# Random features: the mix turned over into four column strips, with transposes back and sixteen steps per group; ternary network: the rounding of the input rows moved to GpSimd

## The chip, the core and the metric

The kernel runs on one core of a Trainium2 chip. The metric is the device time of one execution in microseconds (us). Three runs of the kernel before took 4124.1, 4130.9 and 4137.6 us, median 4130.9.

## The reference, cut to what matters

The program is a small network over 32 sequences of 114 tokens (37 from an image, 77 of text) with 256 features, in float32: tokens, attention by random features, three stages with experts, three softmax attentions, a recurrence, a ternary network. The change touches two of these. In the attention by random features, with 16 heads of 16 features and 128 random directions per head:

```
phi(t)  = concat(cos(t @ Wr + br), sin(t @ Wr + br)) / sqrt(128)
pair    = phi(q) @ phi(k).T                    # 114 x 114, for each head and sequence
out     = (pair @ v) / (sum of pair over keys + 1e-6)
x       = x + concat(heads of out) @ Wp.T + bp
```

In the ternary network each normalized row is put on an integer grid by its largest absolute value (x * grid, rounded), multiplied with ternary weights (gate and up), gated with silu, rounded again by row, and multiplied with a third ternary matrix.

## The kernel before

Both stages work through eight groups of four sequences (456 columns). Each engine has its own instruction list; semaphores hold one back until another has passed a point. A product reads its weights and its streamed operand from SBUF and writes a bank of PSUM, and VectorE or ScalarE copies it out.

**Random features.** A group passes through 16 heads. For head h TensorE's list holds, in this order (`group`): the angles of head h + 2 (two products on row strips of 32 features, into `pp`), the mix of head h - 2 (`mix`), the pairs of head h (`pairs`, eight products into `pa`), and at most one step. VectorE takes the angles down to one turn (`rff_rounded`, `rff_less`), copies the pairs to SBUF (`keep_pair`) and reads some steps; ScalarE makes the cosines and sines (three activations per head) and reads the others.

The steps belong to neighbouring groups: z0 and z1 transpose the normalized rows of the next group, q, k and v are its projections, o0 and o1 transpose this stage's output of the group before, y0 and y1 are its last product, which is added to the residual. A group has 12 of them, in its heads 0 to 11 in the order of `ORDER`; all write one bank (`rff_px`), so each waits until the one before has been read (`step_done`). z and o, q and k are read by ScalarE, one head later; v and y by VectorE, two heads later.

The mix multiplies, for each of four sequences, the pairs (stationary, 114x114) with v and a column of ones (streamed, 17 columns), and so has tokens on the partitions. After every fourth head VectorE copies the bank `rff_pg` to `rff_mixed` (`keep_mix`); after the last quartet it divides by the sums for all 16 heads at once (`divide`), which frees o0.

**Ternary network.** For each group VectorE normalizes the rows and works out their grid (`measure`, `round_rows`), during the tiles j = 0 and 1 of the group before. ScalarE rounds them (`round_rows`, four activations of 114x256) in tile j = 2, behind the silu and ahead of the rounding of the inner rows (`round_inner`); TensorE transposes them (`features`) and ScalarE copies the result out (`bit_xt`), after which TensorE may turn the inner tile, since both use the bank `bit_pi`.

Of the kernel before, what the change touches and what calls it, by code (L numbers as in the profile page):

```python
# [19 lines left out]
ALU = mybir.AluOpType  # L20
# [3 lines left out]
P = 128  # L24
# [5 lines left out]
T = CLS + NTXT  # L30
# [313 lines left out]

ROWS = 32


# [16 lines left out]
def random_feature_attention(c, a):  # L364
# [11 lines left out]
    with ExitStack() as st:  # L376
# [16 lines left out]
        pair = c.sb(st, "rff_pair", [P, 2, N])  # L393
        mixed = c.sb(st, "rff_mixed", [P, H, G, DH + 1])
        inverse = c.sb(st, "rff_inverse", [P, H, G])
        o = c.sb(st, "rff_o", [P, 2, G, D])
# [6 lines left out]
        (w_in, wr_in, cleared, fixed, prep_s, z_ready, step_sum, step_done, angle_sum, less_ready,  # L403
         size_ready, waves_ready, pair_sum, pair_ready, mix_sum, mix_ready, o_ready, link_s) = c.sems(
            "w_in wr_in cleared fixed prep z_ready step_sum step_done angle_sum less_ready "
            "size_ready waves_ready pair_sum pair_ready mix_sum mix_ready o_ready link", "rff")

# [4 lines left out]

        def carried(part, h):

            if h < len(ORDER) and ORDER[h] in steps(part):
                return [(ORDER[h], steps(part).index(ORDER[h]))]
            return []

        with nc.Block() as block:
# [17 lines left out]
            def _(pe):  # L437
# [3 lines left out]
                def step(x, g, q, count, alone=False):  # L441
# [8 lines left out]
                    if x == "z0":  # L450
                        pe.wait_ge(z_ready, g + 1)
                    if x == "o0":
                        pe.wait_ge(o_ready, g + 1)
                    if x[0] in "zo":
                        src = z if x[0] == "z" else o[:, q]
# [39 lines left out]
                def mix(g, parity, h):  # L495
                    pe.wait_ge(pair_ready, H * g + h + 3)
                    if h % 4 == 0:
                        pe.wait_ge(mix_ready, 4 * g + h // 4 + 1)
                    for j in range(G):
                        at = (DH + 1) * (G * (h % 4) + j)  # L500
                        last = pe.matmul(pg[:T, 0, at:at + DH + 1], pair[:T, h % 2, j * T:(j + 1) * T],  # L501
                                         v1[:T, parity, j, h, :], start=True, stop=True)
                    last.then_inc(mix_sum, 1)

                def group(g, q, part):
                    pe.wait_ge(step_done, first_step(g, part))
                    for h in range(H):
                        if h + 2 < H:
                            angles(g, q, h + 2)
                        elif part != "last":  # L510
# [6 lines left out]
                        for x, count in carried(part, h):  # L517
                            step(x, g - 1 if x in LAST else g + 1, 1 - q, first_step(g, part) + count)

# [12 lines left out]
                for h in (H - 2, H - 1):  # L532
                    mix(NG - 1, 1, h)
                for count, x in enumerate(LAST):
                    step(x, NG - 1, 1, BEFORE_LAST + count)

            @block.scalar
            def _(act):
                act.sem_inc(waves_ready, 4)

                def read(x, g, q, count, px=steps_bank):
# [9 lines left out]
                    act.activation(dst, px[:, 0, :N], ACT.Copy).then_inc(step_done, 1)  # L551

                def group(g, q, part):
                    for h in range(H):
                        r = H * g + h
                        act.wait_ge(less_ready, r + 1)
                        act.activation(size[:, h % 2], less[:, h % 4], ACT.Abs, bias=br[:, h:h + 1],  # L557
                                       scale=-1.0).then_inc(size_ready, 1)
                        act.wait_ge(pair_sum, r + 1)
                        act.activation(sines[:, h % 2], less[:, h % 4], ACT.Sin, bias=brs[:, h:h + 1],  # L560
                                       scale=-TAU_IN)
                        act.wait_ge(size_ready, r + 1)
                        act.activation(cosines[:, h % 2], size[:, h % 2], ACT.Sin, bias=quarter[:, 0:1],  # L563
                                       scale=-TAU_IN).then_inc(waves_ready, 1)
                        if h:
                            for x, count in carried(part, h - 1):
                                read(x, g - 1 if x in LAST else g + 1, 1 - q, first_step(g, part) + count)

# [6 lines left out]
                group(NG - 1, 1, "last")  # L575
                for count, x in enumerate(LAST):
                    read(x, NG - 1, 1, BEFORE_LAST + count)

            @block.vector
            def _(dve):  # L580
                normalize(dve, c, z, 0).then_inc(z_ready, 1)
                dve.memset(v1[:, :, :, :, DH:DH + 1], 1.0)
                dve.memset(quarter[:], math.pi / 2)
                prep = Link(dve, prep_s)
# [10 lines left out]
                dve.sem_inc(pair_ready, 2)  # L595
                dve.sem_inc(mix_ready, 1)

                def read(link, x, g, parity, count, px=steps_bank):

                    if x[0] not in "vy":  # L600
# [21 lines left out]

                def keep_mix(g, q):
                    dve.wait_ge(mix_sum, H * g + 4 * q + 3 + 3)
                    dve.tensor_copy(mixed[:T, 4 * q:4 * q + 4].rearrange("p h j d -> p (h j d)"),
                                    pg[:T, 0, :4 * G * (DH + 1)]).then_inc(mix_ready, 1)

                def divide(link, g, parity):
                    dve.wait_ge(mix_ready, 4 * g + 5)
                    link.after(dve.tensor_scalar(inverse[:T], mixed[:T, :, :, DH], 1e-6 * RFF, None, ALU.add))  # L630
                    link.after(dve.reciprocal(inverse[:T], inverse[:T]))
                    dve.tensor_tensor(o[:T, parity].rearrange("p j (h d) -> p h j d", h=H), mixed[:T, :, :, 0:DH],
                                      inverse[:T].unsqueeze(3).to_broadcast([T, H, G, DH]), ALU.mult)\
                       .then_inc(o_ready, 1)

                def group(link, g, q, part):
                    if part == "first":
                        normalize(dve, c, z, g + 1).then_inc(z_ready, 1)
                    for h in range(H):
# [10 lines left out]
                        elif part != "first":  # L650
                            keep_pair(r - 2, H - 2 + h)
                        if h % 4 == 2 and h >= 6:
                            keep_mix(g, h // 4 - 1)
                        if h >= 2:
                            for x, count in carried(part, h - 2):
                                read(link, x, g - 1 if x in LAST else g + 1, 1 - q, first_step(g, part) + count)
# [4 lines left out]
                        if h == 2 and part != "first":  # L661
                            keep_mix(g - 1, H // 4 - 1)
                            divide(link, g - 1, 1 - q)

# [6 lines left out]
                group(link, NG - 1, 1, "last")  # L671
                for h in (H - 2, H - 1):
                    keep_pair(H * (NG - 1) + h, h)
                keep_mix(NG - 1, H // 4 - 1)
                divide(link, NG - 1, 1)
                for count, x in enumerate(LAST):
                    read(link, x, NG - 1, 1, BEFORE_LAST + count)

# [1977 lines left out]
def ternary_network(c, w):  # L2656
# [9 lines left out]
    with ExitStack() as st:  # L2666
# [26 lines left out]
        with nc.Block() as block:  # L2693
# [72 lines left out]
            def _(act):  # L2766
# [3 lines left out]

                def round_rows(g):
                    act.wait_ge(grid_ready, g + 1)
                    for j in range(G):
                        last = act.activation(zr[:T, j, :], z[:T, j, :], ACT.Identity,
                                              bias=shift[:T, 0:1], scale=grid[:T, j:j + 1])
                    last.then_inc(x_ready, 1)

                def features(g):
# [23 lines left out]
                def group(g, final):  # L2802
                    for j in range(G):
# [11 lines left out]

                round_rows(0)
# [4 lines left out]
                group(NG - 1, True)  # L2821

            @block.vector
# [196 lines left out]
```

## Time and profile before

| | |
|---|---|
| median of three runs | 4130.9 us |
| profiled execution, and its span | 4132.17 us, 4130.6 us |
| TensorE busy | 3320.3 us, 80% of the span |
| VectorE, ScalarE, GpSimd busy | 2768.9, 1738.3, 696.7 us |
| random features, first to last products of pairs | 145.1 to 730.3 us |
| ternary network, first rounding to last copy-out | 2801.5 to 3008.8 us |

The profile shows one execution. Busy time is counted per engine; in the lists in order of time a row gives its start, its length, the engine, the line of the kernel, the operation, what it writes and reads, and how many instructions of the kind follow each other, with the idle time ahead of it and what ended that in brackets. A float32 product has two records, so four products are "x8". Products overlap: the distance from one start to the next is what a product costs the list, its own length is more.

### The profile page before, as it was taken

To read this page: it belongs to the slowest core of one execution; us is meant where nothing else is said; L and a number is where in the kernel's file an instruction comes from. 1 tells how busy PE (TensorE), PEld (TensorE's weight loads), DVE (VectorE), ACT (ScalarE), POOL (GpSimd) and SP (SyncE) were. 2 spreads that over 40 slices of the span, in tenths; PEclk is the share of its full clock that TensorE was granted. 3 is DMA by queue.
4 is the path that set the end of the run, shared out by engine and by line. 5 is a ranking of instruction groups with operands and counts; after the bars stand their busy time and mean duration, and the time that the engine had idled before them with its cause. 6 is when DMAs were issued, how large, how long until landed. Compare 5 with 4: busy or idle time off the path is not lost. (4 is left out here: it accounts for less than half of the span.)

```text
span 4130.6 us, 71063 instructions
## 1 busy us (share of the span) xinstructions
PE 3320.3 (80%) x27382; PEld 2533.9 (61%) x27382; DVE 2768.9 (67%) x5034; ACT 1738.3 (42%) x2409; POOL 696.7 (17%) x511
## 2 busy tenths in 40 slices
PE   7899999538856997997794898975678888636997
PEld 4577777538854775766572555544546666536996
DVE  2677776437755775676665878776769888775553
ACT  0576675124423554553002343435646555402442
POOL 0000000144442000001002555450011000011010
PEclk9999998569987998998897999998989999857998
DMA  2000000145621000000001000000000000000001
GB/s 68 14 1 1 1 1 1 59 155 197 199 94 28 2 2 9 2 2 21 1 0 41 1 1 0 0 1 0 0 11 2 2 2 2 1 0 26 10 5 37
DMA packets 47156, 103.08 MB, mean 25 GB/s; under 512 B 12809, under 2 KB 31993, under 8 KB 40697
## 3 DMA queue, kind: packets, MB, share of 16 engines
q1 hardware_dynamic: 38926, 83.94, 6.1%
q0 software_dynamic: 7904, 13.29, 1.1%
q8 instruction: 167, 2.74, 0.3%
q10 hardware_dynamic: 88, 2.52, 0.2%
q14 instruction: 71, 0.58, 0.0%
HBM read 80.69 MB, written 19.01 MB: 24 GB/s over the span
## 5 line engine op out<-in xcount | busy, mean ns | idle before, releaser
L2390 POOL TENSOR_TENSOR gla_taken<-gla_state,gla_qt 128x456 f32<-128x456 f32 x256 | 278.5, 1100 | 276.1 <-DVE gla_state L2621 191.9
L2621 DVE TENSOR_TENSOR_SCAN gla_state<-gla_at,gla_ps 128x460 f32<-128x460 f32 x256 | 267.5, 1094 | 27.8 <-DVE gla_rows L2577 8.0
L2458 PE MATMUL gla_po<-gla_taken,gla_place 128*128 128x456 f32 x512 | 240.1, 552 | 0.0
L2449 PEld LDWEIGHTS gla_ps<-ident,gla_wide 115*128 115x128 f32 x1024 | 115.9, 143 | 152.8 <-issue 84.1
L491 PE MATMUL rff_pa<-rff_cosines 128*114 128x114 f32 x1024 | 200.2, 278 | 4.9 <-ACT rff_cosines L563 4.9
L2039 PE MATMUL top_py<-top_w,top_zt 128*114 x768 | 180.1, 397 | 23.1 <-DVE top_w L2055 23.1
L1318 PE MATMUL xmoe_py<-xmoe_w,xmoe_inner 128*114 128x256 f32 x1536 | 192.5, 281 | 1.2 <-DVE xmoe_inner L1346 1.2
L1318 PEld LDWEIGHTS xmoe_py<-xmoe_w,xmoe_inner 128*114 128x114 f32 x1536 | 189.2, 176 | 4.9 <-issue 1.2
L557 ACT ACTIVATE rff_size<-rff_less,rff_br 128x912 f32<-128x912 f32 x128 | 134.4, 1050 | 137.2 <-DVE rff_less L646 136.4
L491 PE MATMUL rff_pa<-rff_sines 128*114 128x114 f32 x1024 | 190.8, 269 | 0.0
L2449 PE MATMUL gla_ps<-ident,gla_wide 115*128 115x115 f32 x1024 | 148.7, 268 | 50.2 <-DVE gla_state L2621 43.7
L1346 DVE TENSOR_TENSOR xmoe_inner<-xmoe_inner 128x912 fp32r<-128x912 f32 x64 | 70.9, 1108 | 174.9 <-ACT xmoe_inner L1336 174.9
L1043 PE MATMUL blocks_ph<-blocks_xt,blocks_w 128*128 128x256 f32 x1056 | 145.3, 302 | 48.4 <-DVE blocks_xt L1124 34.6
L1306 PE MATMUL xmoe_ph<-xmoe_zt,xmoe_w 128*128 (+1 forms) x768 | 170.7, 371 | 12.9 <-POOL xmoe_w L1292 12.9
L2039 PEld LDWEIGHTS top_py<-top_w,top_zt 128*114 128x114 f32 x768 | 136.8, 178 | 66.1 <-issue 23.2
L644 DVE TENSOR_SCALAR rff_rounded<-rff_pp,rff_br 128x912 f32<-128x912 f32 x128 | 148.8, 1163 | 39.7 <-PE rff_pp L481 39.1
L1043 PEld LDWEIGHTS blocks_ph<-blocks_xt,blocks_w 128*128 128x128 f32 x1056 | 141.1, 210 | 52.2 <-issue 49.6
L160 ACT ACT_TABLE_LOAD x7 | 9.0, 1283 | 381.1 <-PEq L96 367.6
L501 PEld LDWEIGHTS rff_pg<-rff_v,rff_pair 114*114 114x114 f32 x1024 | 114.9, 183 | 85.2 <-issue 61.9
L2065 DVE SCALAR_TENSOR_TENSOR resid<-top_py,top_share,resid 114x256 f32<-114x256 f32 x256 | 112.2, 480 | 70.4 <-PE top_py L2039 61.1
L1306 PEld LDWEIGHTS xmoe_ph<-xmoe_zt,xmoe_w 128*128 128x128 f32 x768 | 141.2, 190 | 26.1 <-POOL xmoe_w L1292 13.7
L1749 ACT ACTIVATE diff_pt<-diff_pp 114x456 f32<-114x456 f32 x256 | 128.0, 549 | 68.2 <-PE diff_pp L1616 66.1
(591 smaller groups left out, 8693.7 us busy)
## 6 DMA issues: line engine op xcount, KB each, us to landing
blocks_w<-in_top_w SPq DMA_DIRECT2D x44, 1024.0 KB, 6.7
top_xd<-first_zero SPq DMA_DIRECT2D x1, 5632.0 KB, 18.4
blocks_x<-top_xd SPq DMA_DIRECT2D x22, 256.0 KB, 4.3
top_yd<-blocks_y POOLq DMA_DIRECT2D x22, 256.0 KB, 4.2
xmoe_w<-in_xmoe_w SPq DMA_DIRECT2D x16, 256.0 KB, 2.8
out<-resid SPq DMA_DIRECT2D x1, 3648.0 KB
patches<-in_patches SPq DMA_DIRECT2D x8, 444.0 KB, 3.3
blocks_b<-in_top_b SPq DMA_DIRECT2D x22, 128.0 KB, 3.6
```

The source lines that it names most:

```text
L491: last = pe.matmul(pa[:T, h % 2, t], waves[:, h % 2, 1, t], waves[:, h % 2, 0, t], start=n == 0, stop=n == 1)
L557: act.activation(size[:, h % 2], less[:, h % 4], ACT.Abs, bias=br[:, h:h + 1], scale=-1.0).then_inc(size_ready, 1)
L644: link.after(dve.tensor_scalar(rounded[:, h % 2], angle, br[:, h:h + 1], ROUND, ALU.add, ALU.add))
L1043: last = pe.matmul(ph[:, n, f % 2 * S:(f % 2 + 1) * S], w1[v][:, u, m, f * P:(f + 1) * P], xts[z][:, u, m, :], start=m == 0 and (v, z) == ...
L1306: last = pe.matmul(ph[:, nf * u + f, :N], w1[x][:, v, k, f * P:(f + 1) * P], r.zt[y][:, k, bass.ds(N * (2 * q + u), N)], start=k == 0 and ...
L1318: last = pe.matmul(py[:T, 2 * u + j // 2, j % 2 * D:(j % 2 + 1) * D], inners[x][:, u, f, j * T:(j + 1) * T], w2[y][:, v, f, :], start=f == ...
L1749: act.activation(pt[:T, n % 2, 4 * x:4 * x + 4, :].rearrange("p x t -> p (x t)"), pp[:T, x % 2, :N], ACT.Copy).then_inc(kept, 1)
L2039: last = pe.matmul(py[:T, 2 * (n % 4) + j, :], r.zt[x][:, k, b * T:(b + 1) * T], parts[y][:, k, bass.ds(2 * D * e, 2 * D)], start=k == 0 a ...
L2390: pool.tensor_tensor(taken[:, w % 4], state[:, w % 4, :, 1:], qt[:, q, w // DH], ALU.mult).then_inc(taken_ready, 1)
L2449: last = pe.transpose(ps[:, w % 4, j * L:(j + 1) * L], wide[:L, w % 4, j, :], c.ident[:L, :L])
L2458: pe.matmul(po[:, m, :N], place[:, e, :], taken[:, w % 4].rearrange("p j t -> p (j t)"), start=e == 0, stop=e == DH - 1).then_inc(o_sum, 1)
L2621: dve.tensor_tensor_scan(state[:, w % 4].rearrange("p j t -> p (j t)"), at[:, q, w // DH].rearrange("p j t -> p (j t)"), ps[:, w % 4, :G * ...
```

## The change

In the random features the mix is turned over: v with the ones, padded with zeros to 32 columns, is the stationary operand, and the pairs are streamed. The four sequences go to four strips of 32 output partitions (`ROWS * j`), the four heads of a quartet to four stretches of 114 columns. ScalarE, not VectorE, copies the full bank out (`keep_mix`), and a new kind of step, m0 to m3, transposes it back with four transposes; VectorE then divides that quartet (`read`, x of "m"). The steps are now 16 per group, one in each head, after the table `SLOTS`: m0 to m2 are of the group itself, m3 and o, y of the group before. `carried` reads that table; `NEXT` and `LAST` are as they were. The separate semaphores for o and the wait at a group's start are gone.

In the ternary network the rounding of the input rows is done by GpSimd in a list of its own, as a multiplication and an addition of the rounding constant.

```diff
+SLOTS = ("z0", "z1", "q0", "m3", "q1", "k0", "k1", "m0", "o0", "o1", "v0", "m1", "v1", "y0", "y1", "m2")
+def slot_steps():
+    plan, count = {}, len(NEXT)
+    for g in range(NG):
+        for h, x in enumerate(SLOTS):
+            of = g + 1 if x in NEXT else g - 1 if x in LAST or x == "m3" else g
+            if 0 <= of < NG:
+                plan[g, h] = x, of, count
+                count += 1
+    return plan, count
...
-        v1 = c.sb(st, "rff_v1", [P, 2, G, H, DH + 1])
+        v1 = c.sb(st, "rff_v1", [P, 2, G, H, ROWS])
...
+                    if x[0] == "m":
+                        pe.wait_ge(mix_kept, 4 * g + k + 1)
+                        for n in range(4):
+                            last = pe.transpose(px[:T, 0, n * P:(n + 1) * P], mixed[:, n * T:(n + 1) * T], c.ident[:])
...
-                        at = (DH + 1) * (G * (h % 4) + j)
-                        last = pe.matmul(pg[:T, 0, at:at + DH + 1], pair[:T, h % 2, j * T:(j + 1) * T],
-                                         v1[:T, parity, j, h, :], start=True, stop=True)
+                        last = pe.matmul(pg[ROWS * j:ROWS * (j + 1), 0, h % 4 * T:(h % 4 + 1) * T],
+                                         v1[:T, parity, j, h, :], pair[:T, h % 2, j * T:(j + 1) * T],
+                                         start=True, stop=True)
...
-                    pe.wait_ge(step_done, first_step(g, part))
...
+                def keep_mix(g, n):
+                    act.wait_ge(mix_sum, H * g + 4 * n + 3 + 3)
+                    act.activation(mixed[:], pg[:, 0, :N], ACT.Copy).then_inc(mix_kept, 1)
...
+                        if h % 4 == 2 and h >= 6:
+                            keep_mix(g, h // 4 - 1)
+                        if h == 2 and part != "first":
+                            keep_mix(g - 1, H // 4 - 1)
...
+                    if x[0] == "m":
+                        dve.wait_ge(step_sum, count + 1)
+                        turned = px[:T, 0, :].rearrange("p (h j d) -> p h j d", h=4, j=G)
+                        link.after(dve.tensor_scalar(inverse[:T], turned[:, :, :, DH], 1e-6 * RFF, None, ALU.add))
+                        link.after(dve.reciprocal(inverse[:T], inverse[:T]))
+                        dve.tensor_tensor(o[:T, parity].rearrange("p j (h d) -> p h j d", h=H)[:, 4 * k:4 * k + 4],
+                                          turned[:, :, :, 0:DH],
+                                          inverse[:T].unsqueeze(3).to_broadcast([T, 4, G, DH]), ALU.mult)\
+                           .then_inc(step_done, 1)
+                        return
...
-                def round_rows(g):
-                    act.wait_ge(grid_ready, g + 1)
...
-                        if j == 2 and not final:
-                            round_rows(g + 1)
...
+            @block.gpsimd
+            def _(pool):
+                def round_rows(g):
+                    pool.wait_ge(grid_ready, g + 1)
+                    for j in range(G):
+                        last = pool.tensor_scalar(zr[:T, j, :], z[:T, j, :], grid[:T, j:j + 1], ROUND,
+                                                  ALU.mult, ALU.add)
+                    last.then_inc(x_ready, 1)
```

How the lists move. TensorE, around a mix in a middle group before, with the step o0 (`rff_o`) behind the pairs of the head ahead:

```order
L457 MATMUL rff_px<-ident,rff_o 128x114 x4
L481 MATMUL rff_pp<-rff_qt,rff_wrq 128x456
L481 MATMUL rff_pp<-rff_kt,rff_wrk 128x456
L501 MATMUL rff_pg<-rff_v,rff_pair 114x17 x4
L491 MATMUL rff_pa<-rff_cosines 114x114
L491 MATMUL rff_pa<-rff_sines 114x114
```

and after, behind the new step m1 (`rff_mixed`):

```order
L469 MATMUL rff_px<-ident,rff_mixed 114x128 x4
L497 MATMUL rff_pp<-rff_qt,rff_wrq 128x456
L497 MATMUL rff_pp<-rff_kt,rff_wrk 128x456
L516 MATMUL rff_pg<-rff_pair,rff_v 32x114 x4
L507 MATMUL rff_pa<-rff_cosines 114x114
L507 MATMUL rff_pa<-rff_sines 114x114
```

The mix keeps its place and its four instructions, with other shapes; the step is one that wasn't there.

VectorE at the turn of a group, before: y1 read into the residual, its statistics, one normalization of a later group, the next head, and the copy of a quartet.

```order
L611 TENSOR_TENSOR resid<-rff_px,resid 114x256 x2
L115 MEMSET rff_six 1x1
L117 BN_STATS rff_six<-resid 114x6 x4
L119 MEMSET rff_six 1x1
L121 BN_AGGR rff_six<-rff_six 114x2 x4
L123 MEMSET rff_six 1x1
L125 COPY moments<-rff_six 114x2 x4
L257 TENSOR_SCALAR rff_z<-resid,moments,rstd 114x256
L644 TENSOR_SCALAR rff_rounded<-rff_pp,rff_br 128x912
L646 SCALAR_TENSOR_TENSOR rff_less<-rff_rounded,rff_pp 128x912
L621 COPY rff_pair<-rff_pa 114x456
L625 COPY rff_mixed<-rff_pg 114x272
```

VectorE at the turn of a group, after: behind y1 and its statistics the next head, and then the read of m2 (three instructions).

```order
L117 BN_STATS rff_six<-resid 114x6 x4
L119 MEMSET rff_six 1x1
L121 BN_AGGR rff_six<-rff_six 114x2 x4
L123 MEMSET rff_six 1x1
L125 COPY moments<-rff_six 114x2 x4
L665 TENSOR_SCALAR rff_rounded<-rff_pp,rff_br 128x912
L667 SCALAR_TENSOR_TENSOR rff_less<-rff_rounded,rff_pp 128x912
L655 COPY rff_pair<-rff_pa 114x456
L630 TENSOR_SCALAR rff_inverse<-rff_px 114x16
L631 RECIPROCAL rff_inverse<-rff_inverse 114x16
L632 TENSOR_TENSOR rff_o<-rff_px,rff_inverse 114x4x4x16
```

y1 has moved from the end of a group's steps to head 14, so its read is in head 0 of the next group; the read of m2 stands between it and the step z0, which shares the bank.

ScalarE in the tile j = 2 of the ternary network, before (silu, rounding of the next group's rows, rounding of the inner rows, copies out of the two transpositions):

```order
L2788 ACTIVATE bit_swish<-bit_pg,bit_back 114x1024
L2772 REGISTER_ALU
L2774 ACTIVATE bit_zr<-bit_z,bit_shift,bit_grid 114x256 x4
L2793 ACTIVATE bit_ir<-bit_inner,bit_shift,bit_igrid 114x1024
L2780 ACTIVATE bit_xt<-bit_pi,bit_shift 128x912
L2799 ACTIVATE bit_it<-bit_pi,bit_shift 128x912
```

and after:

```order
L2796 ACTIVATE bit_swish<-bit_pg,bit_back 114x1024
L2801 ACTIVATE bit_ir<-bit_inner,bit_shift,bit_igrid 114x1024
L2787 REGISTER_ALU
L2788 ACTIVATE bit_xt<-bit_pi,bit_shift 128x912
L2807 ACTIVATE bit_it<-bit_pi,bit_shift 128x912
```

The four activations have left this list; nothing else in it moves. GpSimd's list has 32 of them, four for each group.

## Rows read from the trace of the kernel before

**Rows 1.** Windows view of one group: length; PE, PEld, DVE, ACT, POOL busy; PEclk.

```profile
361.80:435.00 73.20, 73.20 (x518) 53.70 (x517) 54.31 (x81) 50.07 (x57) 0.00 (x0) 1.00 0.00 1
```

**Rows 2.** In order of time, TensorE, heads without a step: start, length, instruction.

```profile
421.13 0.65 PE L481 MATMUL rff_pp<-rff_qt,rff_wrq 32*128 32x456 f32 x1
...
422.10 0.97 PE L501 MATMUL rff_pg<-rff_v,rff_pair 114*114 114x17 f32 x8
422.92 0.43 PE L491 MATMUL rff_pa<-rff_cosines 128*114 128x114 f32 x2
...
425.64 0.97 PE L501 MATMUL rff_pg<-rff_v,rff_pair 114*114 114x17 f32 x8
426.62 0.45 PE L491 MATMUL rff_pa<-rff_cosines 128*114 128x114 f32 x2
```

**Rows 3.** In order of time, all engines, ternary network, tile j = 2.

```profile
2875.12 0.17 DVE L2856 RECIPROCAL bit_grid<-bit_size 114x4 f32<-114x4 f32 x1
...
2877.22 2.06 ACT L2774 ACTIVATE bit_zr<-bit_z,bit_shift,bit_grid 114x256 f32<-114x256 f32 x4
...
2878.07 0.15 DVE L2880 RECIPROCAL bit_igrid<-bit_isize 114x1 f32<-114x1 f32 x1
...
2879.18 1.23 ACT L2793 ACTIVATE bit_ir<-bit_inner,bit_shift,bit_igrid 114x1024 f32<-114x1024 f32 x1
2879.33 1.00 PE L2705 MATMUL bit_pi<-ident,bit_zr 114*128 114x114 f32 x8 [1.74 <-ACT bit_zr L2774]
...
2881.53 1.28 PE L2731 MATMUL bit_pi<-ident,bit_ir 114*128 114x114 f32 x8 [1.20 <-ACT bit_xt L2780]
```

**Rows 4.** In order of time, TensorE, attention of the ternary weights, column strips.

```profile
1450.63 0.40 PE L1631 MATMUL tern_po<-tern_pt,tern_vz 114*32 114x114 f32 x8
1450.85 0.38 PE L1636 MATMUL tern_po<-tern_pt,tern_one 114*32 114x114 f32 x8
...
1452.02 0.38 PE L1636 MATMUL tern_po<-tern_pt,tern_one 114*32 114x114 f32 x8
1452.33 0.61 PE L1580 MATMUL tern_px<-ident,tern_o 114*128 114x114 f32 x4
```

**Rows 5.** The same, three transposes back (L1645).

```profile
1453.55 0.49 PE L1645 MATMUL tern_po<-ident,tern_mixed 128*114 128x128 f32 x3
1453.88 0.55 PE L1580 MATMUL tern_px<-ident,tern_o 114*128 114x114 f32 x4
```

**Rows 6.** By line: VectorE's division and ScalarE's copy in that attention.

```profile
L1840 DVE TENSOR_TENSOR tern_o<-tern_po,tern_inverse x32: 423/424/426, 1303.2 to 1575.6; 114x256 f32<-114x256 f32 x32
L1726 ACT ACTIVATE tern_mixed<-tern_po x32: 457/457/460, 1300.1 to 1573.0; 128x342 f32<-128x342 f32 x32
```

**Rows 7.** In order of time, VectorE at the turn of a group.

```profile
344.27 0.75 DVE L611 TENSOR_TENSOR resid<-rff_px,resid 114x256 f32<-114x256 f32 x2 [2.12 <-PE rff_px L472]
...
347.67 1.16 DVE L644 TENSOR_SCALAR rff_rounded<-rff_pp,rff_br 128x912 f32<-128x912 f32 x1
...
350.43 0.43 DVE L625 COPY rff_mixed<-rff_pg 114x272 f32<-114x272 f32 x1
```

**Rows 8.** In order of time, TensorE in the last group; then windows.

```profile
665.93 0.45 PE L491 MATMUL rff_pa<-rff_cosines 128*114 128x114 f32 x2 [0.73 <-ACT rff_cosines L563]
...
667.00:697.00 30.00, 30.00 (x131) 23.57 (x129) 13.97 (x16) 13.93 (x15) 0.00 (x0) 0.50 0.00 1
```

**Rows 9.** Groups of instructions, GpSimd: line, shapes, count; busy, mean ns; idle before.

```profile
L1534 POOL TENSOR_TENSOR tern_km<-tern_kt,tern_own 128x912 f32<-128x912 f32 x16 | 27.3, 1709 | 231.7 <-ACT tern_kt L1718 231.7
...
L769 POOL COPY top_zr<-top_z 114x1024 f32 x8 | 8.3, 1040 | 658.1 <-DVE top_z L249 658.1
```

**Rows 10.** In order of time, ScalarE, the rounding in three groups.

```profile
2902.25 2.06 ACT L2774 ACTIVATE bit_zr<-bit_z,bit_shift,bit_grid 114x256 f32<-114x256 f32 x4
...
2928.08 2.06 ACT L2774 ACTIVATE bit_zr<-bit_z,bit_shift,bit_grid 114x256 f32<-114x256 f32 x4
...
2951.44 2.06 ACT L2774 ACTIVATE bit_zr<-bit_z,bit_shift,bit_grid 114x256 f32<-114x256 f32 x4
```

More of the change, by code:

```diff
@@ L345 @@
 ROWS = 32
+SLOTS = ("z0", "z1", "q0", "m3", "q1", "k0", "k1", "m0", "o0", "o1", "v0", "m1", "v1", "y0", "y1", "m2")
[8 more added lines that the diff above has]
+    return plan, count
+SLOT_PLAN, AFTER_SLOTS = slot_steps()
 def query_block(s):
@@ L393, in random_feature_attention @@
         pair = c.sb(st, "rff_pair", [P, 2, N])
-        mixed = c.sb(st, "rff_mixed", [P, H, G, DH + 1])
-        inverse = c.sb(st, "rff_inverse", [P, H, G])
+        mixed = c.sb(st, "rff_mixed", [P, N])
+        inverse = c.sb(st, "rff_inverse", [P, 4, G])
         o = c.sb(st, "rff_o", [P, 2, G, D])
@@ L411, in bank_of, with carried @@
             return steps_bank if n == SPREAD - 1 else pp[:, n:n + 1]
[L413 to L417, printed above, removed]
+        def carried(g, h):
+            return [SLOT_PLAN[g, h]] if (g, h) in SLOT_PLAN else []
         with nc.Block() as block:
@@ L496, in mix @@
                     pe.wait_ge(pair_ready, H * g + h + 3)
-                    if h % 4 == 0:
-                        pe.wait_ge(mix_ready, 4 * g + h // 4 + 1)
+                    if h % 4 == 0 and 4 * g + h // 4:
+                        pe.wait_ge(mix_kept, 4 * g + h // 4)
                     for j in range(G):
-                        at = (DH + 1) * (G * (h % 4) + j)
-                        last = pe.matmul(pg[:T, 0, at:at + DH + 1], pair[:T, h % 2, j * T:(j + 1) * T],
-                                         v1[:T, parity, j, h, :], start=True, stop=True)
+                        last = pe.matmul(pg[ROWS * j:ROWS * (j + 1), 0, h % 4 * T:(h % 4 + 1) * T],
+                                         v1[:T, parity, j, h, :], pair[:T, h % 2, j * T:(j + 1) * T],
+                                         start=True, stop=True)
                     last.then_inc(mix_sum, 1)
                 def group(g, q, part):
-                    pe.wait_ge(step_done, first_step(g, part))
                     for h in range(H):
@@ L516, in group @@
                         pairs(H * g + h, h)
-                        for x, count in carried(part, h):
-                            step(x, g - 1 if x in LAST else g + 1, 1 - q, first_step(g, part) + count)
+                        for x, of, count in carried(g, h):
+                            step(x, of, of % 2, count)
                 for count, x in enumerate(NEXT):
@@ L533, in _ @@
                     mix(NG - 1, 1, h)
-                for count, x in enumerate(LAST):
-                    step(x, NG - 1, 1, BEFORE_LAST + count)
+                for count, x in enumerate(("m3",) + LAST):
+                    step(x, NG - 1, 1, AFTER_SLOTS + count)
             @block.scalar
@@ L565, in group @@
                         if h:
-                            for x, count in carried(part, h - 1):
-                                read(x, g - 1 if x in LAST else g + 1, 1 - q, first_step(g, part) + count)
+                            for x, of, count in carried(g, h - 1):
+                                read(x, of, of % 2, count)
                 for count, x in enumerate(NEXT):
@@ L575, in _ @@
                 group(NG - 1, 1, "last")
-                for count, x in enumerate(LAST):
-                    read(x, NG - 1, 1, BEFORE_LAST + count)
+                keep_mix(NG - 1, H // 4 - 1)
+                for count, x in enumerate(("m3",) + LAST):
+                    read(x, NG - 1, 1, AFTER_SLOTS + count)
             @block.vector
@@ L582, in _ @@
                 dve.memset(v1[:, :, :, :, DH:DH + 1], 1.0)
+                dve.memset(v1[:, :, :, :, DH + 1:ROWS], 0.0)
                 dve.memset(quarter[:], math.pi / 2)
@@ L595, in _ @@
                 dve.sem_inc(pair_ready, 2)
[L596 removed]
                 def read(link, x, g, parity, count, px=steps_bank):
[L600 removed]
+                    if x[0] not in "vym":
                         return
                     k = int(x[1])
+                    if x[0] == "m":
[8 more added lines that the diff above has]
+                        return
                     pair_of = (2 * k, 2 * k + 1)
@@ L621, in keep_pair @@
                     dve.tensor_copy(pair[:T, h % 2, :], pa[:T, h % 2, :N]).then_inc(pair_ready, 1)
[L623 to L634, printed above, removed]
                 def group(link, g, q, part):
@@ L651, in group @@
                             keep_pair(r - 2, H - 2 + h)
[L652 to L656, printed above, removed]
+                        for x, of, count in carried(g if h >= 2 else g - 1, (h - 2) % H):
+                            read(link, x, of, of % 2, count)
                         if h >= H - G and g + 2 < NG:
@@ L660, in group @@
                                 last.then_inc(z_ready, 1)
-                        if h == 2 and part != "first":
-                            keep_mix(g - 1, H // 4 - 1)
-                            divide(link, g - 1, 1 - q)
                 link = Link(dve, link_s)
@@ L672, in _ @@
                 for h in (H - 2, H - 1):
+                    for x, of, count in carried(NG - 1, h):
+                        read(link, x, of, of % 2, count)
                     keep_pair(H * (NG - 1) + h, h)
[L674 to L677, printed above, removed]
+                for count, x in enumerate(("m3",) + LAST):
+                    read(link, x, NG - 1, 1, AFTER_SLOTS + count)
 class Routing:
@@ L2769, in _ @@
                 act.wait_ge(ready, 1)
-                def round_rows(g):
-                    act.wait_ge(grid_ready, g + 1)
[L2773 to L2776, printed above, removed]
                 def features(g):
@@ L2821, in _ @@
                 group(NG - 1, True)
+            @block.gpsimd
[6 more added lines that the diff above has]
+                    last.then_inc(x_ready, 1)
+                for g in range(NG):
+                    round_rows(g)
             @block.vector
```

9 lines of the change are left out of this document (3 added, 6 removed).

## Prediction

> **What bounds the kernel now.** I looked first at the stretch of the random features (145 to 735 us, eight groups of 16 heads) in the view of windows. In one whole group of 73.2 us TensorE is busy all the time at full clock, VectorE 54.3 us and ScalarE 50.1 us [rows 1]. So here TensorE's list is the time, and an instruction that leaves it is worth its own length until another engine is late. Then I read that list in order of time. A head without a step takes 3.54 us (from mix to mix, 422.10 to 425.64), made of angles (421.13 to 422.10, 0.97), mix, and pairs (the remaining 1.75) [rows 2]. The mix is four products with 17 streamed columns each, eight records, and it holds the list for 0.82 us in one head and 0.98 in the next [rows 2]; it streams almost nothing, its time is eight weight loads of 114 columns. The chain of waits shows only the last stage of the program and is of no use for this change.
>
> In the ternary network (2801 to 3009 us) no engine is full. There I read one group in order of time: VectorE has the grid ready at 2875.29 (0.17 after its start), ScalarE gets to the rounding only at 2877.22 and is at it until 2879.18, TensorE waits 1.74 us for it, transposes, and waits 1.20 us more for the copy-out, so that it turns the next tile at 2881.53 [rows 3]. Which wait ends last here: ScalarE's own order (rounding ahead of the inner tile and of the copy-out).
>
> **The mix.** Removed: eight records of 0.82 us or more. Added: four products of 32 output columns on four column strips, each streaming 114 columns. The trace has this very shape in the attention of the ternary weights (114x114 streamed, 32 columns, four strips): the first set of eight records holds the list 0.22 us (1450.63 to 1450.85), and the last one until the next full-width product 0.31 (1452.02 to 1452.33) [rows 4]. A single set per head is both first and last: I take 0.22 + (0.31 - 0.195) = 0.33 us, where 0.195 is the pitch inside (seven sets from 1450.63 to 1452.02 are 1.39 us, the first of them 0.22). Bounds: 0.22 (leaving costs nothing) and 0.6 (entry and exit each cost what a set's records last beyond the pitch, 0.40 - 0.195). So a head gains 0.82 - 0.33 = 0.49 us, between 0.22 and 0.76 (0.98 - 0.22). Over 128 heads: 63 us, between 28 and 97.
>
> One rule speaks against this. By the Trainium skill, "TensorEngine Tiling (Array Packing)", section Key Properties, a change of the tiling mode, unlike a change of the tile, drains the engine. A head would now go through three modes (row strips for the angles, column strips, the full width), one change more than before. If each change waited for the whole tail of what runs, the price by rows 4 would be the 0.40 us that a set's records last less the pitch of 0.195, some 0.2 us at entry and again at exit: a mix of 0.6 us instead of 0.33. The trace shows 0.115 at an exit and no change without strips to compare an entry with; this is rival F below.
>
> **The transposes back.** Added: 32 steps (four quartets of heads in eight groups), each with four transposes of 128 rows. Three of them hold the list from 1453.55 to 1453.88, 0.33 us [rows 5], so four are 0.44; upper bound 0.65, where a step outlasts like the record (0.49 for three). That is 14 us (up to 21) back on TensorE. Net on TensorE: -49 us, or about 6 of 73 in a group, down to 67.
>
> **What lies beside it.** VectorE loses four copies and one long divide per group and gets four reads of the transposed bank: one multiply of 114x256 at 0.424 us [rows 6] and two small operations on 16 columns; I take 0.9 us for all three (twice the multiply), 3.6 a group. Even with nothing taken off, 54.3 + 3.6 = 57.9 stays under 67. ScalarE gets four copies of a bank; 342 columns are 0.457 us [rows 6], so 456 are about 0.6: 2.4 a group, 52.5 in all. Neither becomes the bound on average. What is queued behind the new waits: ScalarE's copy waits for the fourth mix of a quartet ahead of the sines of a head; TensorE still has pairs, a step, angles and a mix to do (1.75 + 0.44 + 0.97 + 0.33 = 3.5 us) before it needs those cosines, and ScalarE needs about 0.6 for the copy and two activations; so it is covered. The next quartet's first mix waits for the same copy, with 1.75 us of pairs in front.
>
> The one tight place is the turn of a group. There VectorE reads y1, takes the statistics (344.27 to 347.67, 3.40 us with one normalization of about 0.33 that the new order has elsewhere, so 3.07), does one head (2.76, 347.67 to 350.43) [rows 7], and reads m2: 3.07 + 2.76 + 0.9 = 6.73 us after y1. TensorE comes to z0, which now waits for that read, after two heads of 3.05 and m2: 6.54 us. I take 0.5 us of waiting (the second head can be late too) at each of six turns: 3 us, bounds 0 and 10. In the last group, where no next group's steps pad the list, a head of 3.05 on TensorE is no longer than VectorE's 2.76 plus its reads; I take 2 us lost there.
>
> **The clock in the last group.** There TensorE waited 0.73 us for the cosines at 665.9, and from 667 to 697 the granted clock was 0.50, the lower of its two levels, though the engine had no idle time [rows 8]. Those 30 us held 15 us of work at full clock. With a shorter and denser mix the stretch can be shorter; nothing in the trace decides it. Bounds 15 gained and nothing gained; I take 8.
>
> **Ternary network.** Moved: 32 roundings from ScalarE to GpSimd, which does nothing else there. GpSimd has no such operation in this trace. The nearest rows: a copy of 1024 columns, one input, 1.04 us, and a product of 912 columns, two inputs, 1.71 us [rows 9]. Scaled to 256 columns they are 0.26 and 0.48; since a short instruction isn't shorter in proportion, I add 0.2 and estimate 0.45 to 0.7 each. Four take 1.8 to 2.8 us from 2875.29, so they end between 2877.1 and 2878.1; TensorE waited until 2879.33. Then ScalarE's inner rounding waits only for its own grid, ready at 2878.22 (2878.07 + 0.15), instead of starting at 2879.18, and copy-out and turn follow 0.96 us earlier [rows 3]. Seven groups: 6.7 us. If a rounding took 1.0 us on GpSimd the gain would be nil, at 1.5 us each a group would lose 2 us (14 in all). A group in which the clock fell after these waits takes 25.83 us (2902.25 to 2928.08), one in which it didn't 23.36 (2928.08 to 2951.44) [rows 10]; TensorE's waits here shrink from 2.94 to about 2 us, so I count 3 us for one or two falls that don't come (0 to 15). The first group's rounding is the same length either way. Together 10 us, bounds -14 and 22.
>
> **Sum.** Against the profiled execution's 4132.2 us (span 4130.6 and 1.6 around it; the median of the runs, 4130.9, is 1.3 less): -63 + 14 + 3 + 2 - 8 - 10 = -62, so 4070 us. The forecast is given as 4070 for the median too; 1.3 us is nothing beside the bounds.
>
> **The rivals.**
> - *A: as above*, 4070, own range 4045 to 4095. Chance 0.62.
> - *B: the steps' chain takes over.* Sixteen steps share one bank, and each waits for the read of the one before. If TensorE waits half of VectorE's new reads and of y1 with its statistics in each group, (3.6 + 3.07) / 2 = 3.3 us, eight groups give 27 us back: 4097. For it: VectorE's order puts each read behind two long operations. Against: in the group of rows 1 TensorE had no wait with 12 steps of the same kind. Chance 0.13.
> - *C: the strips don't run together*, and a mix stays at 0.82 us. Then 14 us are added and 10 gained elsewhere: 4136, no change. Against it stand rows 4, the same shape. Chance 0.03.
> - *D: slower.* Place: the turn of the group. If the new wait at z0 does there what the 0.73 us did in the last group, and the low clock holds as long (15 us each time [rows 8]), then seven turns cost 105 us: 4175. It decides from the fifth turn on, since 5 x 15 is more than the 62. For it: the wait is nearly as long as the one in rows 8. Against it: the list between is denser now. Chance 0.06.
> - *E: GpSimd is slow* (1.5 us a rounding): the ternary network loses 14 instead of gaining 10, 4094. For it: no row has the operation; against it, both rows of rows 9 would have to be off by a factor of two. Chance 0.08.
> - *F: each change of strips costs a full tail*: a mix of 0.6 us, so 128 x 0.27 = 35 us less gain, 4105. For it: the head changes modes every microsecond, the attention only every few; against it, the exit of rows 4 at 0.115. Chance 0.08.
>
> A, B, E and F are faster, 0.91; C is within 0.3% (12 us, about what a measurement of this kernel can tell from no change), 0.03; D is slower, 0.06. The range from 4035 to 4115 takes in A, B, E and F, and leaves out C, D and the upper end of the mix's gain.
>
> **What would show it.** Right: a head without a full step of about 3.5 us that now includes a transposition, or a mix of 0.3 to 0.4 us between angles and pairs; a group of about 67 us with TensorE busy and the clock at 1.00; the rounding on GpSimd under 0.75 us and ScalarE's inner rounding right behind VectorE's grid. Wrong: a mix of 0.6 us or more (F, C); waits of TensorE for VectorE's read of a bank in most heads (B); a granted clock of 0.50 over tens of us at the turns of the groups (D); TensorE still waiting over 1.7 us for the rounded rows (E).

## The result, and the profile after

The changed kernel takes 4076.6 us (median of four runs, 4073.6 to 4082.0), the kernel before beside it 4134.3 us (four runs): ratio 0.986, 95% interval 0.9836 to 0.9883. The forecast was 4070, range 4035 to 4115. The profiled execution has a span of 4072.0 us, against 4130.6.

Where the time went is read by stages. VectorE starts each stage's normalization with one instruction on `rstd`; the distances between these starts are the stages' lengths, here in us, each from one profile:

| kernel | random features | recurrence | ternary network | other stages together |
|---|---|---|---|---|
| before | 641.4 | 580.4 | 237.8 | 2671.0 |
| after | 592.9 | 587.1 | 226.3 | 2665.7 |
| change | -48.5 | +6.7 | -11.5 | -5.3 |

(The last column is the span less the three others.) In this profile the first two z0 are 63.7 us apart, with the granted clock at 0.80 from 150 to 160 us; in three later profiles of the same random features it is 1.00 there, and the two are 60.7 us apart. So 3 us of this profile's 592.9 are the clock at the start. The two stages that were changed give 60 us; the recurrence, whose code is the same, takes 7 back.

One whole group of the random features in the windows view (length; PE, PEld, DVE, ACT, POOL busy; PEclk, where PEld are TensorE's weight loads and PEclk is the granted clock), from z0 to z0, before and then after. The window of [rows 1] is 0.4 us short of a whole group:

```profile
361.79:435.40 73.61, 73.61 (x522) 54.11 (x521) 54.72 (x81) 50.48 (x57) 0.00 (x0) 1.00 0.00 1
...
349.21:418.30 69.09, 68.00 (x536) 45.29 (x537) 53.78 (x86) 51.91 (x61) 0.00 (x0) 1.00 0.00 1
```

A group is 4.5 us shorter, but TensorE is no longer busy all the time: 1.09 us are idle. In order of time on TensorE (start, length, instruction), a head with the step m1 and, further down, one without a step, against [rows 2, 5]:

```profile
391.79 0.40 PE L516 MATMUL rff_pg<-rff_pair,rff_v 114*32 114x114 f32 x8
392.12 0.45 PE L507 MATMUL rff_pa<-rff_cosines 128*114 128x114 f32 x2
...
393.81 0.60 PE L469 MATMUL rff_px<-ident,rff_mixed 128*114 128x128 f32 x4
394.34 0.65 PE L497 MATMUL rff_pp<-rff_qt,rff_wrq 32*128 32x456 f32 x1
...
622.88 0.45 PE L507 MATMUL rff_pa<-rff_cosines 128*114 128x114 f32 x2
...
624.66 0.65 PE L497 MATMUL rff_pp<-rff_qt,rff_wrq 32*128 32x456 f32 x1
```

The mix holds the list from 391.79 to 392.12: 0.33 us, where it held it for 0.82 or more. From the pairs to the next angles are 2.22 us with the step (392.12 to 394.34) and 1.78 without (622.88 to 624.66): its four transposes cost 0.44.

The idle time is at the turn of the group, all engines in order of time, against [rows 7]:

```profile
410.79 0.65 PE L497 MATMUL rff_pp<-rff_qt,rff_wrq 32*128 32x456 f32 x1
...
411.09 0.37 PE L488 MATMUL rff_px<-rff_bp,ones 1*114 1x256 f32 x1
...
411.50 0.76 DVE L645 TENSOR_TENSOR resid<-rff_px,resid 114x256 f32<-114x256 f32 x2 [2.06 <-PE rff_px L488]
...
414.57 1.17 DVE L665 TENSOR_SCALAR rff_rounded<-rff_pp,rff_br 128x912 f32<-128x912 f32 x1
...
417.33 0.17 DVE L630 TENSOR_SCALAR rff_inverse<-rff_px 114x16 f32<-114x16 f32 x1
417.53 0.25 DVE L631 RECIPROCAL rff_inverse<-rff_inverse 114x16 f32<-114x16 f32 x1
417.82 0.42 DVE L632 TENSOR_TENSOR rff_o<-rff_px,rff_inverse 114x256 f32<-114x256 f32 x1
...
418.30 0.61 PE L473 MATMUL rff_px<-ident,rff_z 114*128 114x114 f32 x4 [0.85 <-DVE rff_o L632]
```

VectorE reads y1, takes 3.07 us with its statistics (411.50 to 414.57), does one head, and ends m2's read at 418.24; TensorE's z0 has been waiting 0.85 us. This wait is at five of the six middle turns, with 0.85 us each time. About 0.25 us more is lost for cosines in the head behind it.

The ternary network, tile j = 2, all engines, against [rows 3]:

```profile
2800.26 0.17 DVE L2874 RECIPROCAL bit_grid<-bit_size 114x4 f32<-114x4 f32 x1
2800.52 1.85 POOL L2834 TENSOR_SCALAR bit_zr<-bit_z,bit_grid 114x256 f32<-114x256 f32 x4 [23.66 <-DVE bit_grid L2874]
...
2802.56 0.94 PE L2720 MATMUL bit_pi<-ident,bit_zr 114*128 114x114 f32 x8
2803.21 0.15 DVE L2898 RECIPROCAL bit_igrid<-bit_isize 114x1 f32<-114x1 f32 x1
2803.40 1.24 ACT L2801 ACTIVATE bit_ir<-bit_inner,bit_shift,bit_igrid 114x1024 f32<-114x1024 f32 x1 [0.95 <-DVE bit_igrid L2898]
2804.54 1.00 ACT L2788 ACTIVATE bit_xt<-bit_pi,bit_shift 128x912 bf16<-128x912 f32 x1
...
2805.69 1.29 PE L2746 MATMUL bit_pi<-ident,bit_ir 114*128 114x114 f32 x8 [2.18 <-ACT bit_xt L2788]
```

GpSimd rounds four rows in 1.85 us, 0.48 for each. GpSimd is done at 2802.37, and TensorE's products on the rounded rows start at 2802.56 without a wait; ScalarE starts the inner rounding right behind VectorE's grid, and the turn comes 5.43 us after the grid starts; before it was 6.41 (2875.12 to 2881.53).

The last group of the random features in the windows view, after:

```profile
620.00:640.00 20.00, 17.97 (x163) 12.73 (x163) 19.26 (x38) 14.84 (x16) 0.00 (x0) 1.00 0.01 2
640.00:680.00 40.00, 39.99 (x344) 27.81 (x340) 30.30 (x47) 31.20 (x35) 0.00 (x0) 1.00 0.01 1
```

TensorE waits 2 us here, and the clock stays at 1.00; the 30 us at 0.50 of [rows 8] are not there.

### The profile page after: what moved, and what is told of

It reads as the page before. It is cut to its first block and busy times, and to the rows that moved or that the text cites. A ratio compares the mean times of both kernels' runs of the same rounds, so it can differ in the third digit from the quotient of the medians.

```text
span 4072.0 us, 71407 instructions
## 1 busy us (share of the span) xinstructions
PE 3256.3 (80%) x27510; PEld 2450.9 (60%) x27510; DVE 2763.3 (68%) x5075; ACT 1734.8 (43%) x2409; POOL 712.6 (18%) x543
## 3 DMA queue, kind: packets, MB, share of 16 engines
q10 hardware_dynamic: 88, 2.52, 0.2%
## 5 line engine op out<-in xcount | busy, mean ns | idle before, releaser
L507 PEld LDWEIGHTS rff_pa<-rff_cosines 128*114 128x114 f32 x1024 | 144.4, 181 | 31.3 <-issue 21.3
```

Of the source, the lines that this page charges most:

```text
L507: last = pe.matmul(pa[:T, h % 2, t], waves[:, h % 2, 1, t], waves[:, h % 2, 0, t], start=n == 0, stop=n == 1)
```

## The experiments

**Each part alone.** `only_tern` is the kernel before with GpSimd's rounding; `only_rff` the changed kernel with the rounding back on ScalarE (part of its edit):

```diff
+                        if j == 2 and not final:
+                            round_rows(g + 1)
                         round_inner(r, j)
...
-            @block.gpsimd
```

> The kernel before with only the rounding moved to GpSimd. Theory: the parts add up, so the ternary network takes 11 to 12 us less than before (237.8 to about 226) and the rest is as before; total 4134 - 11 = 4123. The random features still have the long stretch at the low clock in the last group (about 30 us at 0.50 from some 667 us on). Rival (the ternary gain of 11.5 in the one profile is mostly chance, falls of the clock that happen to be fewer): only the 0.96 us of the seven groups, 6.7 us, total 4127.

> The changed kernel with the rounding of the ternary rows back on ScalarE. Theory: first to last pairs of the random features 535 us (before 585), total 4134 - 48 = 4086. In the last group the clock stays at 1.00 until the tail. Rival (the last group's fall of the clock comes and goes by chance): the fall is there again, the stretch is some 15 us longer, total about 4100.

`only_tern`: 4123.0 us, ratio 0.998 (0.9968 to 0.9991), network 226.1 us, and the clock at 0.50 from 670 to 690 as before. `only_rff`: 4082.8 us, ratio 0.9885 (0.9867 to 0.9903), network 235.3, first to last pairs 531.7 us, the clock at 1.00 up to the tail. The last group in the windows view, `only_tern` and then `only_rff`:

```profile
670.00:690.00 20.00, 20.00 (x88) 15.83 (x84) 9.04 (x10) 8.28 (x9) 0.00 (x0) 0.50 0.00 0
...
640.00:675.00 35.00, 35.00 (x294) 24.13 (x292) 25.91 (x34) 28.99 (x33) 0.00 (x0) 1.00 0.00 1
```

Both as the theory had it: the parts add up, and the last group's gain goes with the change of the random features, not with chance. The total of `only_tern` alone doesn't exclude its rival, since 0.9991 is 4128 us; the network's length does: 222 to 227 us in all eight profiles with a single rounding on GpSimd, 235 to 239 in the three with ScalarE's.

**All on one strip.**

```diff
-                        last = pe.matmul(pg[ROWS * j:ROWS * (j + 1), 0, h % 4 * T:(h % 4 + 1) * T],
+                        last = pe.matmul(pg[:ROWS, 0, h % 4 * T:(h % 4 + 1) * T],
...
+                dve.memset(pg[:, 0, :], 0.0)
```

> The changed kernel with the four products of a mix all on output partitions 0 to 31, so that nothing can run side by side; the results of three sequences in four are left out. Theory (the gain comes from four strips side by side): a mix holds TensorE's list at least 4 x 0.195 = 0.78 us instead of 0.33, so 128 x 0.45 = 58 us are lost and the total is about 4135, as before the change. Rival (the gain comes from streaming pairs against a 32-column weight, with shorter weight loads, whatever the strips): the mix stays near 0.35 us, total 4077 as the changed kernel.

4135.4 us, ratio 1.0016 (1.0004 to 1.0028). TensorE in order of time, one mix:

```profile
393.25 0.97 PE L516 MATMUL rff_pg<-rff_pair,rff_v 114*32 114x114 f32 x8
394.16 0.45 PE L507 MATMUL rff_pa<-rff_cosines 128*114 128x114 f32 x2
```

0.91 us instead of 0.33, the same eight records. Turning the mix over by itself gains nothing (0.82 to 0.98 before); four strips side by side are the whole of the gain. The random features take 654.9 us, 13.5 more than before the change, because the transposes back are paid all the same. On one strip the four products also write one and the same place, which wasn't taken apart; but products of pairs, which write four different places, follow each other at 0.20 us too (392.41, 392.61 and so on after the change), so four would take 0.80 for that reason alone.

**y ahead of v1.**

```diff
-SLOTS = (... "v0", "m1", "v1", "y0", "y1", "m2")
+SLOTS = (... "v0", "m1", "y0", "y1", "v1", "m2")
```

> The changed kernel with y0, y1 ahead of v1 in the table of slots (v0, m1, y0, y1, v1, m2). Theory (z0 waits at the group's turn because VectorE reads y1 with its statistics one head ahead of m2's read): with y1 a head earlier VectorE is at m2's read 9.9 us after y1, TensorE at z0 after 10.6, so the wait of 0.85 us and the 0.25 behind it go at six turns: 6.6 us less, 4070. Rival (VectorE's 3 us of y1 and its statistics only move the wait a head ahead, to the pairs or to v1): waits of the same sum appear at head 15, total 4077 or more.

4065.6 us, ratio 0.9842 (0.9824 to 0.986). The windows view of one group, z0 to z0:

```profile
346.76:414.47 67.71, 67.71 (x539) 45.30 (x538) 53.71 (x86) 52.01 (x62) 0.00 (x0) 1.00 0.00 1
```

TensorE is busy throughout, no z0 has a wait, and a group is 1.38 us shorter than after the change. So the turn cost 1.4 us, not the 1.1 that stand idle, and it didn't move a head ahead. The other 0.3 is overlap: a z0 that waits starts when the products before it have ended, while here it starts 0.16 us ahead of that (414.47, and the last product of pairs lasts from 414.27 to 414.63), and the second wait of a turn breaks the overlap once more. The last group gains too: its waits for cosines are 0.24 us instead of 2. It was run again beside the changed kernel:

> The changed kernel once more, beside late_v1_again on the same chip and against the same runs of before. Theory and rival alike: about 0.986 of before, 4077.

> late_v1 once more. Theory (the 9.4 us that its one profile shows from the first to the last pairs are there in every run): 9 us under after_again, about 4067. Rival (those are chance of one execution): within 3 us of after_again.

4081.5 us, ratio 0.9869 (0.9854 to 0.9884), against 4067.3 us, 0.983 (0.9816 to 0.9843). The intervals don't meet: this order beats both kernels. First to last pairs are 9.5 us shorter (531.8 and 522.3): 6.5 of it up to the last z0, as the theory had it for the turns, and 3 in the last group.

**Transposes twice.**

```diff
-                        for n in range(4):
+                        for n in (0, 1, 2, 3, 0, 1, 2, 3):
                             last = pe.transpose(px[:T, 0, n * P:(n + 1) * P], mixed[:, n * T:(n + 1) * T], c.ident[:])
```

> The changed kernel with each m step's four transposes issued twice (the second set writes the same again). Theory (TensorE's list is the time, and a step's four transposes cost it 0.44 us): 32 x 0.44 = 14 us more, less about 6 x 0.44 = 2.6 that come out of the waits at the six turns of a group, so 11.5 us more than the changed kernel, about 4088. Rival (the steps' chain through VectorE's reads sets the pace): no change, 4077.

4089.0 us, ratio 0.9897 (0.986 to 0.9933), random features 601.8 us (590.1 to 592.9 in four profiles of the same table with the single transposes). One step of eight transposes, and a group from z0 to z0:

```profile
397.49 1.04 PE L469 MATMUL rff_px<-ident,rff_mixed 128*114 128x128 f32 x8
398.45 0.65 PE L497 MATMUL rff_pp<-rff_qt,rff_wrq 32*128 32x456 f32 x1
...
352.02:422.42 70.40, 69.75 (x553) 47.05 (x553) 54.24 (x86) 51.90 (x61) 0.00 (x0) 1.00 0.00 1
```

A group is 1.31 us longer than after the change: four times 0.43 or 0.44, less the 0.44 by which the wait of z0 shrinks (0.41 instead of 0.85). What is added to TensorE's list is paid; the steps' chain doesn't set the pace outside the turn.

**Rounding twice.**

```diff
+                    for j in range(G):
+                        first = pool.tensor_scalar(zr[:T, j, :], z[:T, j, :], grid[:T, j:j + 1], ROUND,
+                                                   ALU.mult, ALU.add)
+                    first.then_inc(once, 1)
+                    pool.wait_ge(once, g + 1)
```

> The changed kernel with GpSimd rounding each group's rows twice (eight instructions, 3.9 us instead of 1.94). Theory (since the change, ScalarE's copy-out waits for its own inner rounding, which VectorE's grid releases; the rounded rows have about 1 us of slack): of the 1.95 us added 1.0 shows in each of seven groups, so the ternary network takes 233 us instead of 226, total 4084. Rival 1 (the rounding still ends last): all of it, 7 x 1.95 = 14 us, network 240. Rival 2 (no effect, the slack is over 2 us): 226.

4081.3 us, ratio 0.9881 (0.9844 to 0.9917), network 233.3 us. All engines, one group:

```profile
2806.74 1.85 POOL L2839 TENSOR_SCALAR bit_zr<-bit_z,bit_grid 114x256 f32<-114x256 f32 x4
...
2808.65 1.00 PE L2720 MATMUL bit_pi<-ident,bit_zr 114*128 114x114 f32 x8 [1.65 <-POOL bit_zr L2839]
2809.69 1.02 ACT L2788 ACTIVATE bit_xt<-bit_pi,bit_shift 128x912 bf16<-128x912 f32 x1 [0.78 <-PE bit_pi L2720]
```

With 1.95 us more TensorE waits for GpSimd and the copy-out starts late; 7 us for seven groups. So the rounding as it is has about 1 us of slack, and ScalarE's own order ends last.

**What goes before the low clock in the last group.** First the kernel before with each mix of that group issued twice, which takes its wait away; then the changed kernel with the old form of the mix added in that group:

```diff
-                    for j in range(G):
+                    for j in [*range(G), *range(G)] if g == NG - 1 else range(G):
```

```diff
+                    for j in range(G if g == NG - 1 else 0):
+                        last = pe.matmul(pg[:T, 0, G * T:G * T + DH + 1], pair[:T, h % 2, j * T:(j + 1) * T],
+                                         v1[:T, parity, j, h, :DH + 1], start=True, stop=True)
```

> The kernel before, with the four products of each mix of the last group issued twice (the same result). Question: what goes before the 30 us at granted clock 0.50 from 667 us on, which the changed kernel doesn't have. Theory (TensorE's wait of 0.73 us for the cosines at head 8, in a row of heads with no step): the longer list of 0.8 us a head takes the wait away, so the fall goes; 16 x 0.82 = 13 us added and 15 saved, random features 2 us shorter than before, total 4130. Rival (the many short products with 17 columns, not the wait): there are twice as many of them, so the stretch at 0.50 is there or longer, random features 13 to 28 us longer, total 4145 to 4160.

> The changed kernel; in the last group each mix is followed by the four products of the old form as well (pairs stationary, 17 columns streamed), whose results nobody reads. A head of that group gets as long as with all strips on one, where the clock stayed at 1.00 with no wait. Theory (the old form of the mix, which keeps the list busy with weight loads and streams little, brings the clock down in a row of heads with few steps): the granted clock falls to 0.50 in the last group again, for some us at least, though TensorE doesn't wait; random features 13 us longer for the list and more for the fall, 608 us or over. Rival (only the waits of that group matter): no fall before the tail, and 13 us less about 2 of waits, 603 us, total 4088.

`mix_twice_last`: 4138.5 us, ratio 1.0015 (0.9996 to 1.0035), random features 646.0 us; neither answer. Its windows:

```profile
668.00:672.00 4.00, 4.00 (x21) 3.33 (x20) 2.23 (x3) 3.64 (x5) 0.00 (x0) 0.58 0.00 0
...
716.00:726.00 10.00, 10.00 (x48) 8.48 (x47) 5.32 (x7) 3.74 (x4) 0.00 (x0) 0.50 0.00 1
```

No instruction of TensorE has a wait from 582 to 735 us, and the clock still falls twice, for about 3.4 and 10 us instead of 30. `thin_too`: 4090.8 us, ratio 0.9877 (0.9861 to 0.9894), random features 600.5, the clock at 1.00 up to the tail, near what its rival had; one wait of 1.16 us for cosines is left in its last group, so its premise held only in part. So a wait isn't needed for a fall, and the old form of the mix beside the new one doesn't bring it. In three profiles where the old form is the only mix the clock fell in the last group, in none of nine with the new form. These nine also have the steps m and sixteen steps to a group, so the form of the mix alone isn't shown to be the cause. Why, stays open.

## Why the prediction was right

- **What bounds the stage** (TensorE's list): right. `two_turns` and `one_strip` pay what they add, and `late_v1` has TensorE busy for the whole of a group.
- **The mix**, 0.33 us: measured 0.33. The price put together from the first set, the pitch and the exit of a shape elsewhere in the trace held, and rivals C and F fall. (`one_strip` is rival C made: 4135.4 us, where C said 4136.) Beside rival F stood a rule of the Trainium skill, "TensorEngine Tiling (Array Packing)", Key Properties: a change of the tiling mode drains the engine. No run here shows whether it drains, only that both changes of a mix together leave no room for more than the 0.33 less one set's pitch of 0.195, 0.14 us. The prediction put the old mix's 0.82 us down to its eight weight loads; no run separates that: `one_strip`, with loads of 32 columns instead of 114 but 114 streamed instead of 17, takes 0.91.
- **The transposes**, 0.44 us a step: 0.44, and 0.43 for the second set of `two_turns` (0.96 us from the step to the next angles instead of 0.53).
- **The turn of the group**: the place and its cause were named, the size was too small. 6.73 against 6.54 us left 0.2, I took 0.5; it is 0.85, with what follows 1.4, at five turns 7 us instead of 3. The step that was short is VectorE's side: its one head of 2.76 us and reads of 0.9 came out right (414.57 to 418.24 is 3.67), but I counted both engines from the same moment. TensorE's next angles start at 410.79, while y1's last product still ends at 411.46 (411.09 and 0.37) and VectorE's read starts at 411.50: 0.7 us late from the outset. `late_v1` shows that it was the order alone.
- **The last group's clock**: 8 us were counted, half of a bound and not a reading. The fall didn't come at all, so all 15 of [rows 8] came, for a reason that stays open. The two errors, 4 at the turn and 7 here, partly cancel, which is luck. The 2 us for the waits of that group came as counted (1.16 and 0.87, with VectorE busy for 19.26 of those 20 us).
- **Ternary network**: 10 predicted, 11.5 found, 9 by the medians of `only_tern`. Rounding 0.48 us (0.45 to 0.7 estimated), turn 0.98 us earlier per group (0.96 predicted). A group whose clock stays at 1.00 shows the same: 23.36 us before [rows 10] and 22.38 in `after_again`. The rest is clock, but not as the prediction put it: the falls don't stay away, they are in most groups still (0.93 in the mean of a group), and such a group mostly takes 24.1 us instead of 24.8 to 26.1. Rival E falls, and GpSimd has a slack of about 1 us.
- **Rivals B and D** fall: waits for a read stand at the turn only, and the clock is 1.00 in all turns, though z0 waits 0.85 us there. That wait is longer than the 0.73 of [rows 8].
- **The sum**: random features -52 predicted, -48.5 in this profile and -51 in three others; ternary -10 and -11.5. The changed stages gave 60 of the 62 us that were forecast; the recurrence, of which no term spoke, took 7 back, and the other stages gave 5 (in one profile). By the medians the gain is 57.6 us, 4 short.

## What to carry to other kernels

Turning over a small product (here 17 columns streamed against 114 of weights) paid only because the turned form lets several run side by side: on one strip the random features lost all of the gain, 62 us. After such a gain, read the engine that had been second at the places where its work is bunched (here the statistics at a group's turn), and try the order of the steps there before anything else: one name moved by two places in a table was worth another 11 to 14 us. Before an operation moves to an idle engine, look which wait would end last afterwards; that tells how slow the engine may be.

## What the runs showed of the hardware that was not expected

The recurrence, with the same code, takes 579 to 581 us in the profiles with the old random features (three), 587 to 590 in those of the new ones with the table as changed (six, on four strips), 585 in `one_strip`, and 583 with `late_v1` (two). VectorE in order of time at one place of it, before:

```profile
2446.79 2.19 DVE L249 TENSOR_SCALAR gla_z<-resid,moments,rstd 114x256 f32 x4 [1.26 <-issue]
```

and after:

```profile
2395.91 1.47 DVE L249 TENSOR_SCALAR gla_z<-resid,moments,rstd 114x256 f32 x3 [2.31 <-issue]
2398.33 0.41 DVE L249 TENSOR_SCALAR gla_z<-resid,moments,rstd 114x256 f32 x1 [0.95 <-issue]
```

Before these instructions VectorE is idle with nothing in the profile that it waits for, 3.3 us instead of 1.3, and the next transposition of TensorE waits 1.99 us for VectorE's state instead of 0.29. It comes back in a second profile of the same program (2.52 and 1.17). The trace shows one thing more: the pause stands right behind the turn of VectorE's loop (L2641 before, L2656 after), and between that turn and the next instruction the DMA queue that the profile calls "q14 instruction" moves one packet of 8 KB before and two after. Over the whole recurrence they are 21 in the three old profiles and in both of `late_v1`, and 23 in all seven with the table as changed. So the longer pauses go with more loading on that queue; that this loading is what VectorE waits for, and why there is more of it, wasn't tested. And the clock of TensorE fell in the last group without any wait (`mix_twice_last`), and it stayed up through waits of 1.16 and 0.87 us (after).
